# The front stage of a two-layer decoder kernel: the last batch's group norm and output ahead of queries and value turns, the first head pairs ahead of the first keys, one exponential per head's decays

## The chip, the core and the metric

The kernel runs on one core of a Trainium2 chip. The metric is the time of one execution on the device, in microseconds; the time before is the median of three runs. A profile of one execution is taken beside them, with a record of nearly every instruction on every engine: TensorE (PE for its products, PEld for its weight loads), VectorE (DVE), ScalarE (ACT), GpSimd (POOL) and the DMA queue that SyncE (SP) issues.

## What is computed

Two decoder layers with post-norm over x (4 batches of 256 tokens, width 256). Only the first part of layer 0 is touched by the change: a retention with 16 heads of 16, and the preparation of the attention that follows it.

```python
q, k, v = heads((x @ Wq + bq) * scaling), heads(x @ Wk + bk), heads(x @ Wv + bv)
D = jnp.where(causal, jnp.exp(decay[:, None, None] * diff_c), 0.0)
ret = jnp.einsum('bhid,bhjd->bhij', q, k) * D[None]
ret = ret / jnp.clip(jnp.abs(ret.sum(-1, keepdims=True)), 1.0, None)
g = group_norm(jnp.einsum('bhij,bhjd->bhid', ret, v)) * gn_w + gn_b
x = layernorm(x + (silu(x @ Wg + bg) * g) @ Wo + bo)
# the attention after it: q from this x; k, v from a memory of 4 x 512 tokens
q, k, v = fq_sym(q, axis=-1), fq_sym(k, axis=-1), fq_sym(v, axis=2)   # rounded to 8 bits
```

A key or query is scaled by the largest absolute value of its own head and token, a value by the largest of its channel over all 2048 memory tokens. Everything after that (the attention, a mixture of experts, a time mix, a memory read, a feed-forward stage) is the same code before and after.

## The kernel before

`front` (line 149) is one block in which each engine has its own list of instructions, in the order written, with semaphores between them. It handles the four batches one after the other (`for i in range(B)`), and in each of them eight pairs of heads (`for p in range(NP)`).

TensorE (from line 505) turns the batch's x (`turn_x`, 516), projects queries and keys (`project`, 529) and values and gates (`values_gates`, 541). For each pair it makes the scores (`scores`, 556 and 558), VectorE multiplies them with the decays D (`decayed`, 822), and TensorE multiplies the result with the values (`values`, 571). ScalarE copies each four heads out (`heads`, 441), TensorE turns them back (`turn_second` and `turn_first`, 577 and 583), VectorE divides by the clipped row sums (`normalise`, 829 to 835, with the gate's sum at its end). The group norm follows on VectorE (`center`, `squares`, 840 to 846), its power of -0.5 on GpSimd (`group_rstd`, 359 and 360), then `group_scale` and `gated` (850 to 856). TensorE turns the result (`turn_gated`, 595), ScalarE copies it (`post`, 437), TensorE multiplies with Wo (`output`, 607), VectorE adds the residual that GpSimd has made (`residual`, 354) and takes the statistics (`layer_stats`, 862 to 869), GpSimd takes the power (`ln_rstd`), VectorE normalises (`layer_norm`, 874). In batches 1 to 3 the group norm and output of the batch before lie between the pairs of heads; those of the last batch come after the loop.

Between the pairs lies the work for the attention. The memory of a batch is turned (`turn_memory`, 624), the keys (`keys`, 635) and values (`memory_values`, 644) are made from it, VectorE rounds the keys and splits them in three bf16 parts (`take_keys`, `largest_keys`, `round_keys`, `scale_keys`, `first_part`, `other_parts`), TensorE turns them (`turn_keys`, 666). The memory of batch 0 is done ahead of the loop, and VectorE rounds its keys before the first decayed pair. For the queries the normed x is turned (`turn_query_x`, 674), multiplied (`queries`, 681), taken, scaled, rounded and staged on VectorE (`take_queries` 938, `largest_queries`, `round_queries`, `stage_queries` 956), and turned (`turn_queries`, 695) and copied (`queries_turned`, 455). Batches 0 and 1 of them are handled within batch 3, the rest after the loop. There too VectorE takes the largest values (`value_scales`, 927), rounds them (`value_integers`, 933 and 934), and TensorE turns the integers (`turn_values`, 710).

The decays: for each head ScalarE writes exp(decay x distance) twice, 256 wide and again 128 wide for the second half (`decays`, 392 and 393), and GpSimd masks the first 128 columns of both (371). VectorE's list begins with a wait for all ten bias rows.

The order of the tail in TensorE's list before:

```python
            turn_query_x(2, pS[:, 0, :])
            turn_queries(0)
            queries(2, pS[:, 1, :])
            turn_queries(1)
            for k in range(NV):
                turn_values(k)
            turn_queries(2)
            turn_gated(B - 1)
            output(B - 1)
```

## Time and profile before

| | us |
|---|---|
| median of three runs | 948.62 (949.21, 942.64, 948.62) |
| the profiled execution, whole | 942.95 |
| its span, first to last instruction | 940.8 |
| front stage, first product to last copy of turned queries | 6.31 to 224.77 |

In the timeline a row gives the start and the time of an instruction, or of several alike run together (x4), its engine, the line of the kernel, what it writes and reads, and in brackets how long the engine stood before it and what ended that. In the windows a row gives, for one stretch of time, each engine's busy time with its instructions, the TensorE clock that was granted as a share of full speed (1.00 is 2.4 GHz, 0.50 is 1.2 GHz), the DMA engines' share and the rate. The front stage is followed by the attention, which starts at 225 us.

### The profile page before, as it was taken

The numbers are of one execution on the slowest core, as the hardware profiler recorded it, in microseconds if no ns is written. First come the engines' busy times: TensorE is split into PE (matmuls) and PEld (weight loads), VectorE is DVE, ScalarE is ACT, GpSimd is POOL, SyncE is SP. The second block draws the span as 40 slices with busy tenths as digits, with TensorE's granted clock in tenths as the row PEclk, the third lists the DMA queues.
The fourth block names the chain that finished last, engine by engine and source line by source line (L and its number), as shares of the span: only waits on it lengthen the run. The fifth ranks groups of instructions, "written<-read, shape, count | busy, mean of one in ns | idle before, by whom it ended". The sixth has DMA issues, their size and how long they took to land. (4 is left out here: it accounts for less than half of the span.)

```text
span 940.8 us, 14701 instructions
## 1 busy us (share of the span) xinstructions
PE 709.1 (75%) x4937; PEld 418.3 (44%) x4979; DVE 720.2 (77%) x1556; ACT 467.7 (50%) x554; POOL 323.0 (34%) x224
## 2 busy tenths in 40 slices
PE   6899998446777767667667747999998976949653
PEld 5677766332233333333323326565565643626312
DVE  1758769945999999999999953577686848656397
ACT  7143142253888888788878861323232312023471
POOL 3102212300777877677767773000000002110002
PEclk9799999785777887778877777899999967979797
DMA  8000003000555555555545552500000000000001
GB/s 243 27 24 2 1 1 112 1 1 4 110 107 107 103 105 105 96 101 110 103 93 104 105 90 95 186 1 0 1 0 1 0 1 1 1 0 1 1 0 45
DMA packets 153559, 51.37 MB, mean 55 GB/s; under 512 B 137662, under 2 KB 152602, under 8 KB 153498
## 3 DMA queue, kind: packets, MB, share of 16 engines
q1 hardware_dynamic: 152954, 50.11, 24.8%
q8 instruction: 29, 0.48, 0.2%
q10 hardware_dynamic: 544, 0.52, 0.2%
q14 instruction: 32, 0.26, 0.1%
HBM read 16.01 MB, written 1.05 MB: 18 GB/s over the span
## 5 line engine op out<-in xcount | busy, mean ns | idle before, releaser
L1185 DVE TENSOR_SCALAR_CACHE_REDUCE att_sc<-att_pS 128x1024 f32<-128x1024 f32 x256 | 310.1, 1215 | 5.5 <-ACT att_pr L1242 2.3
L1242 ACT ACTIVATE att_pr<-att_sc,att_nb,sq_all 128x2048 uint8<-128x2048 f32 x128 | 268.0, 2094 | 53.2 <-DVE att_nb L1197 53.0
L1123 POOL CAST att_pt<-att_pk 128x2048 bf16<-128x2048 uint8 x128 | 242.2, 1893 | 110.3 <-DMA att_pk<-att_pr 108.5
L1145 PE MATMUL att_pS<-kT,qT 128*128 128x512 bf16 x470 | 189.5, 487 | 95.5 <-DVE att_sc L1185 85.6
L1145 PEld LDWEIGHTS att_pS<-kT,qT 128*128 (+1 forms) x512 | 31.2, 102 | 182.3 <-issue 124.4
L1156 PEld LDWEIGHTS att_pO<-V,att_pt 128*128 128x128 bf16 x2048 | 76.3, 102 | 54.2 <-issue 28.8
L1433 POOL TENSOR_SCALAR rstd<-mv 128x2 f32<-128x2 f32 (+1 forms) x22 | 5.5, 249 | 269.0 <-DVE mv L1425 269.0
L1156 PE MATMUL att_pO<-V,att_pt 128*128 128x16 bf16 x2048 | 74.1, 173 | 8.6 <-POOL att_pt L1123 8.6
L1664 ACT ACTIVATE moe_h<-moe_pU,bcol 128x512 f32<-128x512 f32 x32 | 22.0, 687 | 93.2 <-PE moe_pU L1584 93.2
L1584 PE MATMUL moe_pU<-moe_xT,wup 128*128 128x512 f32 x128 | 62.7, 616 | 0.0
L1607 PE MATMUL moe_pE<-wdn,moe_hh 128*128 128x256 f32 x192 | 46.6, 386 | 1.6 <-DVE moe_xt L1752 1.6
L1733 DVE SCALAR_TENSOR_TENSOR moe_az<-moe_pZ,bcol,moe_h 128x512 f32<-128x512 f32 x32 | 24.0, 750 | 30.0 <-ACT moe_tz L1680 29.8
L1607 PEld LDWEIGHTS moe_pE<-wdn,moe_hh 128*128 128x128 f32 x192 | 36.8, 194 | 18.7 <-issue 12.7
L441 ACT ACTIVATE fr_oF<-fr_pA 128x256 f32<-128x256 f32 x16 | 6.2, 386 | 65.5 <-PE fr_pA L571 65.5
L822 DVE TENSOR_TENSOR fr_ret<-fr_pS,qT 128x768 f32<-128x768 f32 x32 | 30.6, 955 | 7.3 <-PE fr_pS L556 6.7
L1592 PE MATMUL moe_pZ<-moe_h,wsw 128*128 128x512 f32 x64 | 34.1, 615 | 2.2 <-DVE moe_az L1733 2.1
L1584 PEld LDWEIGHTS moe_pU<-moe_xT,wup 128*128 128x128 f32 x128 | 24.7, 199 | 21.7 <-issue 20.8
L1752 DVE SCALAR_TENSOR_TENSOR moe_xt<-moe_pE,moe_w,moe_xt 128x256 f32<-128x256 f32 x80 | 33.2, 477 | 0.6
L1680 ACT ACTIVATE moe_tz<-moe_pZ,moe_bswh 128x512 f32<-128x512 f32 x32 | 22.0, 687 | 21.7 <-PE moe_pZ L1592 21.7
L571 PE MATMUL fr_pA<-fr_ret,fr_vext 128*32 128x128 f32 x384 | 27.8, 281 | 4.6 <-DVE fr_ret L822 4.5
L359 POOL TENSOR_SCALAR fr_vs<-fr_vs 128x32 f32<-128x32 f32 x4 | 1.2, 309 | 82.7 <-DVE fr_vs L846 82.7
L455 ACT ACTIVATE qT<-fr_pS 128x1024 bf16<-128x1024 bf16 x16 | 15.5, 1041 | 23.5 <-PE fr_pS L695 23.3
(287 smaller groups left out, 1226.6 us busy)
## 6 DMA issues: line engine op xcount, KB each, us to landing
wdn<-in_ctx SPq DMA_DIRECT2D x4, 512.0 KB, 5.4
att_pk<-att_pr SPq DMA_TRANSPOSE x128, 3.1
ffn_wf<-in_L_ffn_w_gating SPq DMA_DIRECT2D x2, 1024.0 KB, 5.9
mem<-in_ctx SPq DMA_DIRECT2D x4, 512.0 KB, 9.3
ffn_wf<-in_L_ffn_w_linear SPq DMA_DIRECT2D x1, 1024.0 KB, 9.5
out<-X SPq DMA_DIRECT2D x4, 256.0 KB, 2.1
X<-in_x SPq DMA_DIRECT2D x1, 768.0 KB, 6.4
wup<-in_L_ffn_Wup SPq DMA_DIRECT2D x2, 384.0 KB
```

The costliest lines, as they stand in the source:

```text
L571: last = nc.tensor.matmul(pF[o, min(part, 1), :], vext[:, part // 2, h, :], r, start=(part < 2), stop=(part != 1))
L822: nc.vector.tensor_tensor(out=ret[:, p % 2, :, :], in0=pS[:, 2 * (p % 2):2 * (p % 2) + 2, 0:S + P], in1=D[:, h:h + 3:2, :], op=ALU.mult).t ...
L1123: nc.gpsimd.tensor_copy(pt[:, r, :].rearrange("p (j b q) -> p j b q", b=2, q=P), pk[:, r, :, :].bitcast(U8).rearrange("p j (q b) -> p j b ...
L1145: last = nc.tensor.matmul(pS[:, half, n * 512:(n + 1) * 512], qT[:, h, bass.ds((2 * i + c) * P, P)], kT[:, h // 2, k0:k0 + 512], start=Tru ...
L1156: last = nc.tensor.matmul(pO[:, c, h * HD:(h + 1) * HD], pt[:, u % R, k * P:(k + 1) * P], V[:, k, h * HD:(h + 1) * HD], start=(k == 0), st ...
L1185: nc.vector.tensor_scalar(sc[:, r, half * HK:(half + 1) * HK], pS[:, half, :], 1.0, None, ALU.mult, ALU.max, accum_out=mx[:, r, half:half ...
L1242: nc.scalar.activation(pr[:, r, :], sc[:, r, :], ACT.Exp, bias=nb[:, r:r + 1], scale=sq[:, bass.ds(gu, 1)], accum_out=den[:, c, h:h + 1]). ...
L1584: last = nc.tensor.matmul(pU[:, k % 2, :], wup[:, c, n, :], xT[:, it % 2, c, :], start=(c == 0), stop=(c == EC - 1))
L1592: nc.tensor.matmul(pZ[:, :], wsw[:, min(n, N), :], h0[:, k % 3, :], start=True, stop=True).then_inc(s_z, 1)
L1607: last = nc.tensor.matmul(o, hh[:, k % 4, t * P:(t + 1) * P], wdn[:, n, :], start=True, stop=True)
L1733: nc.vector.scalar_tensor_tensor(out=az[:, k % 2, :], in0=pZ[:, :], scalar=bcol[:, BSW + min(n, N):BSW + min(n, N) + 1], in1=h0[:, k % 3, ...
L1752: ins = nc.vector.scalar_tensor_tensor(out=x, in0=o, scalar=w[:, it % 2, t, n:n + 1], in1=x if n else X[:, ch * CT + t, :], op0=ALU.mult, ...
```

## The change

On SP the loads of the bias columns move ahead of the memory, and three of the bias rows (values, gates, memory keys) ahead of the memory's weights, with a semaphore of their own. ScalarE makes one exponential per head, GpSimd masks the first 128 columns only, in two halves of heads, and VectorE copies them to the second place (`decays_again`). TensorE starts with the scores of batch 0 right after its values and gates; keys(0), memory_values(0) and turn_memory(1) move between the pairs of heads, as do VectorE's operations on the first keys. The largest values are taken batch by batch (`largest_values`, into the new `vpart`), and the rounding is split in `round_values`, at the end of batch 2, and `value_integers`, in the tail. The gate's sum leaves `normalise` as `gate`. After the loop the last batch's group norm, turn and output go ahead of the turns of queries 2 and of the values, which use the banks of pA (`abank`) in place of pY; GpSimd's list follows. Lines at the ends of the diff's pieces are context; new tiles and semaphores are left out.

```diff
+FIRST_ROWS = ("L0_attn_bv", "L0_attn_bg", "L0_xattn_bk")
+HALVES = (range(H // 2), range(H // 2, H))
 def pair(p):
...
         sp.dma_start(wqkvg[:, m, :, :], fm(d[name])).then_inc(s_wqk[m], 16)
-    sp.dma_start(mem, tok(d["ctx_2048"][0])).then_inc(s_mem, 16)
-    fetch(sp, kvw["first_loads"])
     for m, name in enumerate(("L0_attn_bq", "L0_attn_bk")):
...
             sp.dma_start(dst, d[name][c * P:(c + 1) * P].unsqueeze(1)).then_inc(s_b, 16)
+    sp.dma_start(mem, tok(d["ctx_2048"][0])).then_inc(s_mem, 16)
+    def bias_rows(names, done):
+        for name in names:
+            src = d["L0_xattn_bkv"][0:E] if name == "L0_xattn_bk" else d[name]
+            sp.dma_start(rows[:, ROW[name], :], src.partition_broadcast(P)).then_inc(done, 16)
+    bias_rows(FIRST_ROWS, s_rows[0])
+    fetch(sp, kvw["first_loads"])
     sp.dma_start(X[:, 2:NT, :], x_d[:, 2:NT, :]).then_inc(s_x[1], 16)
-    for name, i in ROW.items():
-        src = d["L0_xattn_bkv"][0:E] if name == "L0_xattn_bk" else d[name]
-        sp.dma_start(rows[:, i, :], src.partition_broadcast(P)).then_inc(s_rows, 16)
+    bias_rows([name for name in ROWS if name not in FIRST_ROWS], s_rows[1])
     sp.dma_start(wo[:, :, :], fm(d["L0_attn_Wo"])).then_inc(s_wo, 16)
...
     nc.gpsimd.memset(g["brow"][:, :], 0.0).then_inc(s_zero, 1)
+    nc.gpsimd.memset(kst[:, :, :, 3 * HD:64], 0.0)
+    nc.gpsimd.memset(qst[:, :, :, :], 0.0).then_inc(s_z, 1)
...
-    pool.wait_ge(s_D, 2)
-    for c0 in (0, S):
-        nc.gpsimd.affine_select(out=D[:, :, c0:c0 + P], in_=D[:, :, c0:c0 + P], compare_op=ALU.is_ge, fill=0.0,
-                                base=0, pattern=[[0, H], [1, P]], channel_multiplier=-1).then_inc(s_Dm, 1)
-    nc.gpsimd.memset(kst[:, :, :, 3 * HD:64], 0.0)
-    nc.gpsimd.memset(qst[:, :, :, :], 0.0).then_inc(s_z, 1)
+    for n, hs in enumerate(HALVES):
+        pool.wait_ge(s_D, n + 1)
+        nc.gpsimd.affine_select(out=D[:, hs[0]:hs[-1] + 1, 0:P], in_=D[:, hs[0]:hs[-1] + 1, 0:P], compare_op=ALU.is_ge, fill=0.0,
+                                base=0, pattern=[[0, H // 2], [1, P]], channel_multiplier=-1).then_inc(s_Dm, 1)
     pool.wait_ge(s_x[1], 16)
-    pool.wait_ge(s_rows, 16 * len(ROWS))
+    pool.wait_ge(s_rows[1], 16 * (len(ROWS) - len(FIRST_ROWS)))
     residual(0)
...
         group_rstd(i)
-        ln_rstd(i)
-        if i + 1 < B:
+        if i + 1 < B - 1:
+            ln_rstd(i)
             residual(i + 1)
+        elif i + 1 == B:
+            ln_rstd(i - 1)
+            residual(i)
+            ln_rstd(i)
...
         for h in heads:
-            nc.scalar.activation(D[:, h, 0:S], diff[:, :], ACT.Exp, scale=decay[:, h:h + 1])
-            last = nc.scalar.activation(D[:, h, S:S + P], diff[:, 0:P], ACT.Exp, scale=decay[:, h:h + 1])
-        last.then_inc(s_D, 1)
+            last = nc.scalar.activation(D[:, h, 0:S], diff[:, :], ACT.Exp, scale=decay[:, h:h + 1])
+        return last
...
         act.wait_ge(s_vtp, k + 1)
-        nc.scalar.activation(V[:, 4 * k:4 * k + 4, :], yb(k % 2).rearrange("p (j e) -> p j e", j=4), ACT.Copy).then_inc(s_vt, 1)
+        nc.scalar.activation(V[:, 4 * k:4 * k + 4, :], abank(k % 2).rearrange("p (j e) -> p j e", j=4), ACT.Copy).then_inc(s_vt, 1)
...
     act.wait_ge(s_dist, 1)
-    decays(range(H // 2))
+    decays(HALVES[0][:5])
     x_turned(0)
+    decays(HALVES[0][5:]).then_inc(s_D, 1)
     memory_turned(0)
-    decays(range(H // 2, H))
+    decays(HALVES[1]).then_inc(s_D, 1)
     act.wait_ge(s_bq, 1)
...
     heads(B - 1, HG - 1)
-    query_x(2, pS[:, 0, :])
     queries_turned(0)
     queries_turned(1)
+    post(B - 1)
+    query_x(2, pS[:, 0, :])
     for k in range(NV):
...
     queries_turned(2)
-    post(B - 1)
     query_x(3, pS[:, 0, :])
...
         else:
-            pe.wait_ge(s_vt, NV - 1)
+            pe.wait_ge(s_gT, B - 1)
         for c in range(EC):
...
         else:
-            pe.wait_ge(s_vt, NV)
+            pe.wait_ge(s_y, B - 1)
         for t in range(2):
...
         if k < 2:
-            pe.wait_ge((s_gT, s_y)[k], B - 1)
+            pe.wait_ge(s_at, B)
         else:
...
             for c in range(EC):
-                last = nc.tensor.transpose(yb(k % 2)[:, (j * EC + c) * P:(j * EC + c + 1) * P],
+                last = nc.tensor.transpose(abank(k % 2)[:, (j * EC + c) * P:(j * EC + c + 1) * P],
                                            vi[:, c, k0:k0 + 2 * P - 1:2], identb[:, :])
...
     project(0)
-    keys(0)
     values_gates(0)
-    memory_values(0)
-    pe.wait_ge(s_x[1], 16)
-    pe.wait_ge(s_wo, 16)
-    pe.wait_ge(s_w, kvw["loaded"])
     for i in range(B):
-        if i + 1 < B:
-            turn_memory(i + 1)
         if i:
+            if i + 1 < B:
+                turn_memory(i + 1)
             values_gates(i)
...
                 scores(i, p + 1)
-            if p == 1:
+            if i == 0 and p == 0:
+                keys(0)
+            if i == 0 and p == 1:
+                memory_values(0)
+                turn_memory(1)
+            if p == (1 if i else 2):
                 if i + 1 < B:
...
                 pe.wait_ge(s_gT, B - 2)
+                pe.wait_ge(s_w, kvw["loaded"])
                 queries(0, pY[:, 0, :])
...
                 turn_keys(i, 0)
+                if i == 0:
+                    pe.wait_ge(s_x[1], 16)
                 if i + 1 < B:
...
                 turn_second(i, p // 2 - 1)
-        if i:
-            output(i - 1)
+        if i == 1:
+            pe.wait_ge(s_wo, 16)
         if i + 1 < B:
+            if i:
+                output(i - 1)
             project(i + 1)
-        turn_first(i)
+            turn_first(i)
+    turn_first(B - 1)
+    output(B - 2)
+    turn_queries(0)
+    turn_queries(1)
+    turn_gated(B - 1)
     turn_query_x(2, pS[:, 0, :])
-    turn_queries(0)
+    output(B - 1)
     queries(2, pS[:, 1, :])
-    turn_queries(1)
     for k in range(NV):
...
     turn_queries(2)
-    turn_gated(B - 1)
-    output(B - 1)
     turn_query_x(3, pS[:, 0, :])
...
+    def decays_again(n):
+        hs = HALVES[n]
+        dve.wait_ge(s_Dm, n + 1)
+        chain(nc.vector.tensor_copy(D[:, hs[0]:hs[-1] + 1, S:S + P], D[:, hs[0]:hs[-1] + 1, 0:P]))
     def normalise(i):
...
         nc.vector.tensor_tensor(out=att[:, :, :, :], in0=A[:, :, :, 0:HD], in1=spread(rs), op=ALU.mult).then_inc(s_at, 1)
+    def gate(i):
         dve.wait_ge(s_gt, i + 1)
...
+    def largest_values(i):
+        dve.wait_ge(s_vf, EC * (i + 1))
+        chain(nc.vector.tensor_reduce(out=vpart[:, :, i], in_=vf[:, :, i * MEM:(i + 1) * MEM], axis=AX.X, op=ALU.max,
+                                      apply_absolute_value=True))
     def value_scales():
-        dve.wait_ge(s_vf, EC * B)
-        chain(nc.vector.tensor_reduce(out=vmax[:, :], in_=vf[:, :, :], axis=AX.X, op=ALU.max, apply_absolute_value=True))
+        chain(nc.vector.tensor_reduce(out=vmax[:, :], in_=vpart[:, :, :], axis=AX.X, op=ALU.max))
         chain(nc.vector.tensor_scalar(vmax[:, :], vmax[:, :], 1.0 / 127.0, 1e-8, ALU.mult, ALU.max))
...
-    def value_integers():
+    def round_values():
         for c in range(EC):
             chain(nc.vector.tensor_scalar(vf[:, c, :], vf[:, c, :], vrec[:, c:c + 1], MAGIC, ALU.mult, ALU.add))
+    def value_integers():
+        dve.wait_ge(s_vgp, B)
         nc.vector.tensor_scalar(vi, vf[:, :, :], MAGIC, None, ALU.subtract).then_inc(s_vi, 1)
...
-    dve.wait_ge(s_rows, 16 * len(ROWS))
-    take_keys(0)
+    dve.wait_ge(s_rows[0], 16 * len(FIRST_ROWS))
     values_gates(0)
-    largest_keys()
-    round_keys()
-    scale_keys()
+    decays_again(0)
     dve.wait_ge(s_z, 1)
-    dve.wait_ge(s_Dm, 2)
     for i in range(B):
         for p in range(NP):
+            if i == 0 and p == 4:
+                decays_again(1)
             decayed(i, p)
-            if p == 0:
+            if i == 0 and p == 0:
+                take_keys(0)
+                largest_keys()
+            if i == 0 and p == 1:
+                round_keys()
+                scale_keys()
+            if p == (0 if i else 2):
                 first_part(i)
...
                 center(i - 1)
-            if p == 2:
-                if i:
-                    squares(i - 1)
-                if i + 1 < B:
-                    take_keys(i + 1)
+            if p == 2 and i:
+                squares(i - 1)
+            if p == (2 if i else 3) and i + 1 < B:
+                take_keys(i + 1)
             if p == 3:
...
             if p == 4:
+                if i == 0:
+                    dve.wait_ge(s_rows[1], 16 * (len(ROWS) - len(FIRST_ROWS)))
                 if i + 1 < B:
...
             scale_keys()
-        else:
-            largest_queries(1)
-        if i:
-            layer_stats(i - 1)
-        normalise(i)
-        if i + 1 < B:
+            if i:
+                layer_stats(i - 1)
+            normalise(i)
+            gate(i)
+            if i == 0:
+                largest_values(0)
+                largest_values(1)
+            elif i == 1:
+                largest_values(2)
+            else:
+                largest_values(3)
+                value_scales()
+                round_values()
             values_gates(i + 1)
-        if i:
-            layer_norm(i - 1)
+            if i:
+                layer_norm(i - 1)
+    normalise(B - 1)
     center(B - 1)
     squares(B - 1)
+    gate(B - 1)
+    layer_stats(B - 2)
+    largest_queries(1)
     round_queries()
-    value_scales()
-    value_integers()
+    stage_queries(1)
     group_scale(B - 1)
     gated(B - 1)
-    stage_queries(1)
+    layer_norm(B - 2)
+    value_integers()
+    layer_stats(B - 1)
     take_queries(2, pS[:, 1, :])
     largest_queries(2)
+    layer_norm(B - 1)
     round_queries()
     stage_queries(2)
-    layer_stats(B - 1)
     dve.wait_ge(s_w, kvw["loaded"])
...
         nc.vector.tensor_scalar(wp[:, c, :], wp[:, c, :], vmax[:, c:c + 1], None, ALU.mult)
-    layer_norm(B - 1)
     take_queries(3, pS[:, 1, :])
```

## Rows read from the trace of the kernel before

**Rows 1.** The page, busy time of the engines (us, share of span, instructions).
```profile
PE 709.1 (75%) x4937; PEld 418.3 (44%) x4979; DVE 720.2 (77%) x1556; ACT 467.7 (50%) x554; POOL 323.0 (34%) x224
```

**Rows 2.** Windows: stretch, length, busy time by engine, PEclk, DMA share, GB/s.
```profile
29.30:31.90 2.60, 0.02 (x2) 0.00 (x0) 2.53 (x4) 0.00 (x0) 0.00 (x0) 0.66 0.53 176
31.90:41.20 9.30, 9.29 (x36) 6.96 (x36) 4.39 (x5) 0.00 (x0) 0.00 (x0) 0.55 0.00 0
...
61.90:98.40 36.50, 34.85 (x282) 26.47 (x281) 27.59 (x41) 11.89 (x22) 7.45 (x5) 1.00 0.06 16
...
137.80:165.10 27.30, 24.77 (x239) 19.04 (x237) 23.34 (x41) 6.17 (x10) 5.66 (x2) 1.00 0.35 97
```

**Rows 3.** Timeline of VectorE where batch 2 ends and batch 3 begins.
```profile
137.19 0.68 DVE L835 SCALAR_TENSOR_TENSOR fr_gt<-fr_gt,fr_gp 128x512 f32<-128x512 f32 x1
...
141.14 0.69 DVE L813 TENSOR_TENSOR fr_vext<-fr_pA,rows 128x512 f32<-128x512 f32 x1 [3.27 <-issue]
```

**Rows 4.** Timeline of the start: start us, us, engine, line, operation.
```profile
2.75 0.47 SPq L310 DMA_DIRECT2D wdn<-in_ctx  x1
...
5.44 1.13 SPq L315 DMA_DIRECT2D fr_bq<-in_L_attn_bq  x2
...
9.82 2.18 PE L624 MATMUL fr_pY<-ident,wdn 128*128 128x128 f32 x8 [2.43 <-DMA wdn<-in_ctx]
...
11.80 4.24 PE L529 MATMUL fr_pS<-fr_xT,fr_wqkvg 128*128 128x256 f32 x16
...
19.33 3.62 PE L541 MATMUL fr_pA<-fr_wqkvg,fr_xT 128*128 128x256 f32 x16
```

**Rows 5.** Timeline of the tail, from the last copy of heads on.
```profile
165.83 0.39 ACT L441 ACTIVATE fr_oF<-fr_pA 128x256 f32<-128x256 f32 x1
...
167.56 0.69 DVE L862 TENSOR_TENSOR fr_y<-fr_pY,fr_xr 128x512 f32<-128x512 f32 x1 [0.80 <-PE fr_pY L607]
...
169.24 0.16 DVE L829 TENSOR_SCALAR fr_rs<-fr_pA 128x32 f32<-128x32 f32 x1
...
170.40 1.26 POOL L354 TENSOR_TENSOR fr_xr<-X,rows 128x512 f32<-128x512 f32 x1
170.66 1.55 DVE L835 SCALAR_TENSOR_TENSOR fr_gt<-fr_gt,fr_gp 128x512 f32<-128x512 f32 x1
172.25 0.73 DVE L874 TENSOR_SCALAR X<-fr_y,mv,rstd 128x256 f32<-128x256 f32 x2
...
175.28 0.69 DVE L846 TENSOR_REDUCE fr_vs<-fr_y 128x32 f32<-128x512 f32 x1
...
203.86 1.99 PE L607 MATMUL fr_pY<-fr_wo,fr_gT 128*128 128x256 f32 x8 [1.26 <-ACT fr_gT L437]
...
210.93 3.68 PE L681 MATMUL fr_pS<-wqx,fr_xq 128*128 128x256 f32 x8 [0.69 <-ACT fr_xq L445]
...
214.65 0.69 DVE L938 TENSOR_TENSOR fr_qf<-fr_pS,rows 128x512 f32<-128x512 f32 x1 [5.12 <-PE fr_pS L681]
...
218.78 0.77 DVE L956 COPY fr_qst<-fr_qi 128x384 bf16<-128x384 bf16 x4
...
222.83 1.94 ACT L455 ACTIVATE qT<-fr_pS 128x1024 bf16<-128x1024 bf16 x2 [0.21 <-PE fr_pS L695]
```

**Rows 6.** Groups by line and form, 0 to 225 us: count | busy us, mean ns | idle before.
```profile
L392 ACT ACTIVATE qT<-fr_diff,fr_decay 128x256 f32<-128x256 f32 x16 | 8.0, 497 | 1.6 <-DMA fr_decay<-in_L_attn_decay 1.6
...
L393 ACT ACTIVATE qT<-fr_diff,fr_decay 128x128 f32<-128x128 f32 x16 | 6.2, 390 | 0.0
...
L927 DVE TENSOR_REDUCE fr_vmax<-fr_vf 128x2 f32<-128x4096 f32 x1 | 4.4, 4419 | 0.0
...
L933 DVE TENSOR_SCALAR fr_vf<-fr_vf,fr_vrec 128x2048 f32<-128x2048 f32 x2 | 2.6, 1286 | 0.1
```

**Rows 7.** Timeline of batch 1: GpSimd's power and a VectorE operation within it.
```profile
76.82 5.46 POOL L360 TENSOR_TENSOR fr_vs<-fr_vs,neghalf 128x32 f32<-128x32 f32 x1
...
79.25 1.23 DVE L922 TENSOR_TENSOR fr_kst<-wup,fr_kst 128x1024 bf16<-128x1024 f32 x1
```

More of the change, by code:

```diff
@@ L214, in front @@
         vmax = sb("vmax", [P, EC])
+        vpart = sb("vpart", [P, EC, B])
         vrec = sb("vrec", [P, EC])
@@ L229, in front @@
         sbank = lambda k: pS[:, k, :].bitcast(BF16)
+        abank = lambda k: pA[:, k, :].bitcast(BF16)
         s_dl = sem("decay_loaded")
@@ L236, in front @@
         s_wo = sem("output_weights_loaded")
-        s_rows = sem("bias_rows_loaded")
+        s_rows = [sem("first_bias_rows_loaded"), sem("bias_rows_loaded")]
         s_mem = sem("memory_loaded")
```

## The prediction

> **What bounds the kernel.** I read the page's busy shares first, then the windows by stretch, then the timeline of the front stage, which is the only function that the diff touches (from the start to about 225 us of the 940.8). On the page no engine is full: TensorE 75%, VectorE 77% [rows 1], an average over stages that is no use for this change. The windows split the front stage into three parts with different limits. In the middle batches TensorE is the bound: 34.85 us busy of 36.50, at full clock [rows 2]. In the last batch it is VectorE: 23.34 us busy of 27.30, and 3.27 of the 3.96 idle lie in one gap at its beginning [rows 2, 3]. At the two ends neither is. At the start TensorE runs without a break from 9.82 us, stands for 2.60 us (29.30 to 31.90) until VectorE hands over the first decayed pair, and for the 9.30 us after it the granted clock is 0.55, so mostly its lower level of 1.2 GHz [rows 2, 4]. At the end, from 166 to 224.8 us, the engines hand one thing to the next: group norm, its power on GpSimd, gate, turn, output, layer norm, queries, turn [rows 5]. The chain of waits printed by the profile reaches back only to the feed-forward stage, so the chain in the front stage has to be followed, and every microsecond it loses shifts all that follows.
>
> **The start.** Removed: 16 narrow exponentials of 0.39 us, 6.2 us of ScalarE [rows 6]; the copies that replace them are two on VectorE, of 128x1024 elements. No row has that copy; a 128x2048 scalar operation took 1.29 us, so half of it is 0.64, and a 128x1024 operation with two inputs took 1.23 [rows 6, 7]. I take 0.7, the single-input row being the nearer. The first copy sits between the gate sum and the first decayed product and is covered by keys(0), 3.6 us of TensorE that now stand there (its 16 products have the shape of the value and gate products, 3.62 us [rows 4]). Without that cover it would cost 0.7. The second falls before pair 4 and is covered by the batch's TensorE work. The masks on GpSimd are half as wide as before, and the memsets move ahead of them into time in which GpSimd only waits; nothing is queued behind them that anybody needs sooner.
>
> TensorE's total work up to the end of batch 0 stays the same: keys(0), memory_values(0) and turn_memory(1) move from before the first scores to between them. So the gain is what TensorE loses there now: 2.6 us of standing, plus 9.30 x (1 - 0.55) = 4.2 us of low clock that followed it [rows 2]. Taken off it are new waits. The first scores are followed by a wait for the value and gate sums, two additions of the shape of the y add, 0.69 us each [rows 5], less some 0.7 in which scores(0, 0) still runs: 0.7 us. The loads of four bias columns now go ahead of the memory load on SP's queue: two of them took 1.13 us, so the load issued at 2.75 goes 2.3 us later [rows 4]. It took 7.07 us until TensorE could start on it, much longer than its 0.47 us of issue, so it was mostly waiting behind the loads ahead of it; I take 0.8 us later, bounds 0 and 2.3. Behind it on TensorE are project(0) and the value and gate products. Against it, turn_memory(0) no longer waits for the turned x, which is ready earlier by ScalarE's shorter list: 0.4 back, net 0.4. SP's queue also has three bias rows ahead of the key and value weights, and those are wanted only at keys(0), near 22 us; they are issued near 8 us, so about 14 us of room. ScalarE could be late with the queries and keys: after the memory is turned come eight exponentials of 0.50 and six copies that I put at 0.5 [rows 6], 7.0 us, against project(0) and the products, 4.24 + 3.62 = 7.9 us on TensorE; a wait of 0 to 0.5, I take 0. The memory turn of batch 1 waits inside the loop for ScalarE's copy of the values: 0.6 with the smaller hand-overs. Gain at the start: 2.6 + 4.2 - 0.7 - 0.4 - 0.6 = 5.1 us, bounds 3.1 and 5.9.
>
> **The join of batches 2 and 3.** The largest absolute value and the rounding of the memory's values leave the tail for the ends of batches 0 to 2. Batches 0 and 1 take two and one quarter of the 4.42 us reduction, 2.2 and 1.1 us [rows 6], and VectorE stands 3.27 us there in each, while TensorE makes the next values and gates (the same gap comes three times; one of them is shown [rows 3]). Batch 2 takes a quarter (1.1), three small operations (0.6) and the two roundings (2.6): 4.3 us and the gaps between, where 3.27 are free [rows 3, 6]. So the first sum of batch 3 is 1.2 us late, and batch 3 is bound by VectorE: all of it passes through. Loss 1.2 us, bounds 0.5 (the other 0.7 us idle in that batch soak it up) and 1.5.
>
> **The tail.** I follow the new order from one event both kernels have, the copy of the last head group at 166.22 us (on the old time axis) [rows 5]. Turning it is five products; eight wider ones take 2.0 at 203.86, so 0.75. Normalise, center and squares: the old sequence from 169.24 to 175.97 is 6.73, less the gate 1.55 and the layer norm 0.7 inside it, so 4.5; done at 171.5. Then two things run side by side. GpSimd's power takes 5.46 [rows 7] and some 0.3 for the small operation ahead of it: 177.3. VectorE does the gate 0.7, layer_stats(2) 1.7 (167.56 to 169.24), and largest, round and stage of queries 1, which are the 4.9 from 214.65 to 219.55 less the 0.7 of taking: 4.2. That ends at 178.1, just behind the power, so VectorE is the later of the two. Scale and gate are four operations of 0.69, 2.8, plus 0.9, because GpSimd's residual(3) now falls there: beside the old residual at 170.40 the gate took 1.55 in place of 0.68 [rows 3, 5]. Gated at 181.8. On TensorE turn_queries(1) stands ahead of turn_gated(3); paced by ScalarE's copies it takes the 5.2 us from 219.55 to 224.77, so ScalarE is free for post(3) at 183.3, later than the gate's turn; post 0.7 (a copy of half that width took 0.39), output(3) 2.0 as at 203.86 [rows 5], queries(2) 2.0: 188.0. The value integers on VectorE (2.6 at most) are done by 185 and hidden, layer_stats(3) lies beside queries(2). Then take to stage 4.9 with layer_norm(3) 0.7 inside: 193.6. turn_queries(2) 5.2, ScalarE's copy 0.6: 199.4. queries(3): 2.0 at full clock as at 203.86, 3.68 at the low one as at 210.93 [rows 5]; I take the second, since it was this group that was slow, after a TensorE that had worked little: 203.1. Take to stage 4.9, turn 5.2: 213.2, against 224.77. Gain 11.6 us. If queries(3) is fast too it is 13.3, and 14.2 if residual(3) meets nothing; if output(3) and queries(2) are also at the low clock, 8.2.
>
> **Sum.** -5.1 + 1.2 - 11.6 = -15.5 us; bounds -10.1 (3.1 less 1.2 and 8.2) and -19.6. The profiled execution took 942.95, so 927.4 by its level. The three timed runs are 949.21, 948.62 and 942.64: one at that level and two 6 us above, and the trace does not say why. A median of new runs may fall on either; I add 2.6 and say 930.0.
>
> A rule that speaks against the tail. The power took 5.46 us from 76.82, and in it the two-input operation at 79.25 took its usual 1.23 us [rows 7]: GpSimd's power does not hold VectorE. The Trainium skill (SBUF — State Buffer, "Who interferes with whom") says that a VectorE instruction with two SBUF inputs contends with a GpSimd instruction that reads SBUF, and that the loser is blocked for the whole instruction. By it the rounding of queries 1 would wait for the power's end at 177.3 and all behind it would be 1.7 us later; by the row it costs nothing, and the sum goes by the row. The residual beside the gate [rows 5] agrees with the rule.
>
> **Rivals.** First, the start gives nothing: the memory load lands 2.3 us later, and TensorE's small waits in batch 0 bring the low clock again as the 2.60 us did [rows 2]. Then 942.95 + 1.2 - 11.6 = 932.5, as a median 935. For it: the first wait after the scores has no row in batch 0. Against: batches 1 and 2 have such waits and kept clock 1.00 [rows 2]. Second, the tail's TensorE work stays at the low clock throughout: gain 8.2, so 930.8, as a median 933.4. For it: TensorE stands from 173 to 178 on the old axis, before turn_queries(1); against: in the old tail the clock came back while it turned queries. Third, the power blocks two-input operations: the rounding of queries 1, due at 171.5 + 0.7 + 1.7 + 1.7 = 175.6, starts at 177.3 and all behind it is 1.7 later, so 929.1, as a median 931.7. Against it [rows 7]. Fourth, both ends fail together: 935.9 and, in an upper run, 942, no change that can be told. Fifth, slower: the low clock does not end after 9 us but holds through batches 0 and 1, in which TensorE is the bound. Each microsecond there costs 0.45 [rows 2]; it decides from 34 us (15.5 / 0.45), and over some 70 us it would cost 32: 959. Against: the same work with the same short waits ran at 1.00 from 61.90 on.
>
> **Chances.** Forecast 0.60, start lost 0.14, slow tail 0.13, blocked by the power 0.05, both ends 0.05, slower 0.03. One per cent, 9.5 us, is about what a measurement of this kernel can tell from no change. Faster by more than that means below 939.1: the first four cases but for a part of the second in an upper run, 0.87; within 1% 0.10; slower 0.03. The range takes the bounds 923 and 933 with the spread of the runs: 921 to 939.
>
> **What would show it.** First decayed pair before 24 us (now 30.90, when TensorE had stood); granted clock 1.00 through batch 0, keys(1) in 3.7 us; turn_first(0) some 5 us earlier. Batch 3's first sum near 1.2 us late against its product. In the tail, the power directly behind squares and about 5.5 us after the turn of the last heads, output(3) before the value turns, the last turn of queries some 47 us after the last head copy in place of 58.6. The forecast is wrong if TensorE stands at keys(0) for weights, if the clock falls in batch 0, or if output(3) waits long behind turn_queries(1).

## The result, and the profile after

The changed kernel takes 932.37 us (median of four runs, 929.18 to 933.10) against 948.38 for the kernel before beside it (942.64 to 949.21): a ratio of 0.9836, 95% interval 0.9813 to 0.9859. The forecast was 930.0 in a range of 921 to 939. The profiled execution took 929.18, its span is 927.5; that of before took 942.95 with 940.8.

The page hardly moves: TensorE is busy 702.8 us against 709.1, VectorE 722.2 against 720.2 [rows 1]. The first line of the page of after:

```profile
PE 702.8 (76%) x4937; PEld 418.3 (45%) x4979; DVE 722.2 (78%) x1562; ACT 463.1 (50%) x538; POOL 322.1 (35%) x224
```

What moved is read from the windows. These cut the changed front stage at events that every variant has: the first decayed product, the first sums of batches 1, 2 and 3, the end of the last head copy, the end of the last copy of turned queries (columns as in [rows 2]):

```profile
21.71:62.41 40.70, 39.54 (x292) 28.84 (x291) 29.10 (x37) 13.78 (x24) 1.29 (x1) 1.00 0.19 58
62.41:98.89 36.48, 34.85 (x282) 26.50 (x284) 28.82 (x43) 11.91 (x21) 7.88 (x5) 1.00 0.01 2
98.89:140.44 41.55, 38.05 (x280) 28.34 (x280) 32.62 (x49) 10.82 (x19) 7.85 (x5) 0.92 0.00 1
140.44:167.33 26.89, 23.80 (x215) 17.73 (x215) 23.40 (x39) 7.28 (x12) 5.66 (x2) 0.87 0.36 98
167.33:212.29 44.96, 25.27 (x209) 20.92 (x209) 28.97 (x69) 20.64 (x23) 9.63 (x7) 0.77 0.00 0
```

In the profile of before the same cuts lie at 30.90, 67.58, 104.04, 141.14, 166.22 and 224.77 us. So the sum of batch 1 comes 5.17 us earlier, batch 1 lasts as long as it did (36.48 against 36.46), batch 2 is 4.45 longer, batch 3 is 1.81 longer, and the tail is 13.59 shorter. What lies behind the front stage is 0.8 shorter (715.2 against 716.0), 714 to 719 in the other profiles. Batches 2 and 3 were not forecast so: their granted clock is 0.92 and 0.87, where before had 1.00. A stretch at 0.50 in the middle of a batch is called a fall below. The one in batch 2, its first, second and last window of 1 us (length, TensorE's busy time, granted clock, DMA):

```profile
102.00:103.00 1.00, 1.00 (x14) 0.54 0.00 0
103.00:104.00 1.00, 1.00 (x6) 0.50 0.00 0
...
108.00:109.00 1.00, 1.00 (x4) 0.55 0.00 0
```

**The start.** The timeline around the first pair, TensorE's lines and then VectorE's:

```profile
10.16 1.97 PE L638 MATMUL fr_pY<-ident,wdn 128*128 128x128 f32 x8 [2.67 <-DMA wdn<-in_ctx]
11.92 4.32 PE L543 MATMUL fr_pS<-fr_xT,fr_wqkvg 128*128 128x256 f32 x16
...
19.62 0.70 PE L572 MATMUL fr_pS<-fr_qs,fr_ks 32*128 32x256 f32 x4
...
21.22 0.70 PE L572 MATMUL fr_pS<-fr_qs,fr_ks 32*128 32x256 f32 x4 [0.68 <-DVE fr_gp L836]
...
20.99 0.68 DVE L850 COPY qT<-qT 128x1024 f32<-128x1024 f32 x1
21.71 0.96 DVE L843 TENSOR_TENSOR fr_ret<-fr_pS,qT 128x768 f32<-128x768 f32 x1
```

The memory's turn starts 0.34 later than in [rows 4], the wait for the two sums is 0.68, the new copy takes 0.68, the first decayed product starts at 21.71, and batch 0 runs at clock 1.00.

**The join of batches 2 and 3**, VectorE's line of the rounding and the two it delays, and last the same scores in the profile of before:

```profile
137.80 2.61 DVE L967 TENSOR_SCALAR fr_vf<-fr_vf,fr_vrec 128x2048 f32<-128x2048 f32 x2
140.44 0.69 DVE L834 TENSOR_TENSOR fr_vext<-fr_pA,rows 128x512 f32<-128x512 f32 x1
...
141.83 0.70 PE L572 MATMUL fr_pS<-fr_qs,fr_ks 32*128 32x256 f32 x4 [1.90 <-DVE fr_vext L834]
...
142.53 0.70 PE L558 MATMUL fr_pS<-fr_qs,fr_ks 32*128 32x256 f32 x4 [0.63 <-DVE fr_vext L813]
```

The 3.27 us idle of [rows 3] are full, and TensorE waits 1.90 behind the first scores, where it waited 0.63.

**The tail**, the answers to [rows 5]:

```profile
166.94 0.39 ACT L454 ACTIVATE fr_oF<-fr_pA 128x256 f32<-128x256 f32 x1
...
172.13 0.69 DVE L876 TENSOR_REDUCE fr_vs<-fr_y 128x32 f32<-128x512 f32 x1
172.74 0.68 DVE L865 SCALAR_TENSOR_TENSOR fr_gt<-fr_gt,fr_gp 128x512 f32<-128x512 f32 x1
...
173.58 5.43 POOL L372 TENSOR_TENSOR fr_vs<-fr_vs,neghalf 128x32 f32<-128x32 f32 x1
176.85 0.69 DVE L920 TENSOR_TENSOR fr_qf<-fr_qf,fr_qrec 128x512 f32<-128x512 f32 x1
...
180.45 1.33 POOL L366 TENSOR_TENSOR fr_xr<-X,rows 128x512 f32<-128x512 f32 x1
180.66 1.66 DVE L885 TENSOR_TENSOR fr_att<-fr_att,rows 128x512 f32<-128x512 f32 x1
...
185.07 1.99 PE L621 MATMUL fr_pY<-fr_wo,fr_gT 128*128 128x256 f32 x8 [0.41 <-ACT fr_gT L450]
...
200.14 1.99 PE L695 MATMUL fr_pS<-wqx,fr_xq 128*128 128x256 f32 x8 [1.52 <-ACT fr_xq L458]
...
210.35 1.94 ACT L468 ACTIVATE qT<-fr_pS 128x1024 bf16<-128x1024 bf16 x2 [0.21 <-PE fr_pS L709]
```

The power starts directly behind the squares, the output product of batch 3 stands at 185.07, 18.1 us behind the start of the last head copy (38.0 in [rows 5]), and the last queries are made at full clock in 1.99 us, where before took 3.68.

### The profile page after: what moved, and what is told of

Read it like the earlier page. It is cut to its first block and busy times, and to the rows that moved or that the text cites. A ratio compares the mean times of both kernels' runs of the same rounds, so it can differ in the third digit from the quotient of the medians.

```text
span 927.5 us, 14693 instructions
## 1 busy us (share of the span) xinstructions
PE 702.8 (76%) x4937; PEld 418.3 (45%) x4979; DVE 722.2 (78%) x1562; ACT 463.1 (50%) x538; POOL 322.1 (35%) x224
## 5 line engine op out<-in xcount | busy, mean ns | idle before, releaser
L1198 PE MATMUL att_pS<-kT,qT 128*128 128x512 bf16 x470 | 182.8, 471 | 101.5 <-DVE att_sc L1238 91.3
L572 PE MATMUL fr_pS<-fr_qs,fr_ks 32*128 32x256 f32 x128 | 24.0, 452 | 3.8 <-DVE fr_vext L834 3.2
```

Of the source, the lines that this page charges most:

```text
L572: last = nc.tensor.matmul(pS[:, 2 * (p % 2) + b, 0:S], k[:, 0:P], q, start=True, stop=True)
L1198: last = nc.tensor.matmul(pS[:, half, n * 512:(n + 1) * 512], qT[:, h, bass.ds((2 * i + c) * P, P)], kT[:, h // 2, k0:k0 + 512], start=Tru ...
```

## The experiments

Two questions were open. Do the parts add up as forecast? And why did batches 2 and 3 grow by more than the 1.2 us of the join: through the change, or as something that both kernels have in some executions? The second matters, since runs of the kernel before differ by 6 us among themselves.

**1. The changed kernel again, unaltered** (no edit).

> The changed kernel once more, unaltered. In its first profile the granted clock fell to its lower level in batch 2 (102 to 109 us) and in batch 3 (143 to 150 us), which the kernel before does not show there; by the trace this cost 3.2 and 1.8 us. Theory P (the change's waits make it): the clock falls at the same two places again. Theory C (the fall meets one of several short waits by chance of its phase): the low stretches lie elsewhere, or are missing, with the same instructions and the same waits. Time 929 to 933 us; the last copy of turned queries ends at 212 us by P, and anywhere from 207 to 214 by C.

Measured: 931.70 us (928.97 to 933.37, five runs; before beside it 947.81). In its profile batch 2 lasts 38.37 us and the clock there is 1.00; batch 3 lasts 28.65 with a fall. Same program, same waits, another pattern of falls: they are no fixed part of the change. The last queries, too, came out the other way, at the lower clock. The windows of batches 2 and 3, the two waits around batch 2's first pair, behind which no fall came this time (run 7 shows them in the first profile), and the last queries:

```profile
99.90:138.27 38.37, 34.86 (x280) 26.16 (x280) 32.52 (x49) 10.83 (x19) 7.86 (x5) 1.00 0.00 1
138.27:166.92 28.65, 25.57 (x215) 18.87 (x215) 23.39 (x39) 7.28 (x12) 5.66 (x2) 0.82 0.33 92
...
101.29 0.70 PE L572 MATMUL fr_pS<-fr_qs,fr_ks 32*128 32x256 f32 x4 [0.63 <-DVE fr_vext L834]
...
102.76 0.85 PE L585 MATMUL fr_pA<-fr_ret,fr_vext 128*32 128x128 f32 x12 [0.54 <-DVE fr_ret L843]
...
199.70 3.78 PE L695 MATMUL fr_pS<-wqx,fr_xq 128*128 128x256 f32 x8 [0.75 <-ACT fr_xq L458]
```

**2. The start alone**, the order of the tail (ScalarE's part of it shown) and the largest value and the rounding as before:

```diff
+            query_x(2, pS[:, 0, :])
             queries_turned(0)
             queries_turned(1)
-            post(B - 1)
-            query_x(2, pS[:, 0, :])
...
             queries_turned(2)
+            post(B - 1)
```

> The kernel before with the start's part of the change alone (order of loads, one exponential, scores ahead of the first keys); tail, values and their rounding as before. If the parts add up as the account of the two traces has it, turn_first(0) ends at 56.9 us in place of 62.1, VectorE's rounding does not lengthen the join, and the time is 5.2 us below before: 943 where before is 948.4. Rival: what the start gains is taken back by the clock or by waits in the batches after it, and the time is within 1.5 us of before.

Measured: 944.02 us (938.58 to 944.91), ratio 0.9949 [0.9917, 0.9981], so 3.8 us gained. VectorE's idle 3.27 us ahead of the first sums are there as in [rows 3], and yet the clock falls in batches 2 and 3 (40.34 and 27.06 us). So the falls come without the steps that the change puts into the joins.

**3. The tail and the joins alone**, the start as before (TensorE's part of it, by its core):

```diff
             project(0)
+            keys(0)
             values_gates(0)
+            memory_values(0)
...
             for i in range(B):
+                if i + 1 < B:
+                    turn_memory(i + 1)
                 if i:
-                    if i + 1 < B:
-                        turn_memory(i + 1)
                     values_gates(i)
...
-                    if i == 0 and p == 0:
-                        keys(0)
-                    if i == 0 and p == 1:
-                        memory_values(0)
-                        turn_memory(1)
```

> The kernel before with the tail's part alone (last batch's group norm and output first, values' largest and rounding at the ends of batches). Account by parts: +1.2 us at the join of batches 2 and 3, 13.6 us less from the last copy of heads to the last turned queries (58.6 to 45), so 12.4 below before: 936. Rival: part of the 13.6 us came from a good clock in that one profile (queries(3) at full speed), and the tail is 11.6, so 10.4 below before: 938.

Measured: 935.98 us (933.36 to 936.78), ratio 0.9871 [0.9845, 0.9896], so 11.8 us gained. With the 3.8 of the start that is 15.6; both together gained 16.1 beside the same runs of before. The two parts add up to within 0.5. Within each of them no run separates the steps, except for runs 4 and 6.

**4. The rounding of the values moved** from the join to the gap ahead of the last group norm:

```diff
                         value_scales()
-                        round_values()
...
+            round_values()
             normalise(B - 1)
```

> The changed kernel with one move: the two roundings (2.61 us) leave the end of batch 2 for the 2.90 us in which VectorE waits for the last heads to be turned. Theory: the overrun at the join, 1.2 us, is on the path and goes away, the roundings are hidden in their new place, so 1.2 us less than the changed kernel; VectorE waits about 1.4 us before batch 3's first sum and the roundings end before normalise(3) can begin. If the longer wait of TensorE there (1.90 us against 0.63) is what brought the low clock in batch 3, another 1.8 us less. Rival: batch 3 has room that the overrun only uses up, no gain.

Measured: 932.16 us (929.58 to 932.89), ratio 0.9828 [0.9805, 0.9851]; nothing against run 1 in the median. The profile does show the overrun gone: with a fall in each, batch 2 lasts 40.30 us against 41.55 in the first profile of after, and the tail is no longer than in run 1 (46.74 against 46.72, both with the last queries at the lower clock). Five runs that scatter over 3.3 us can't tell a gain of 1.25. VectorE again waits, 1.42 us, ahead of batch 3's first sum, and the fall in batch 3 is there all the same (28.65 us), so it does not need the longer wait of 1.90 us.

**5. The kernel before again, unaltered.**

> The kernel before, unaltered, for a second profile of it. Its first profiled execution took 942.95 us and its granted clock was 1.00 in batches 1 to 3; the other runs lie at 948 to 949. Theory (the spread is the clock of batches 2 and 3): an execution of 947 to 949 us shows stretches of 6 to 12 us at a clock near 0.5 in batch 2 and batch 3, which make these two batches 2 to 3 us longer each than the 36.5 us and the 29 us of the first profile, and an execution near 943 us shows none. Rival: a slow execution has a clock of 1.00 in batches 1 to 3, and its 5 to 6 us lie elsewhere (in the start, the tail or behind the front).

Measured: 947.64 us (942.38 to 948.99, ten runs, two of them near 942.5). The profiled execution took 947.62; its windows, cut at the same events:

```profile
30.90:66.73 35.83, 33.99 (x254) 25.44 (x256) 19.56 (x25) 11.32 (x20) 0.00 (x0) 0.90 0.06 21
66.73:103.20 36.47, 34.89 (x282) 26.51 (x284) 27.59 (x42) 11.91 (x21) 7.88 (x5) 1.00 0.01 2
103.20:143.54 40.34, 37.35 (x274) 27.97 (x276) 28.32 (x44) 10.82 (x19) 7.84 (x5) 0.92 0.00 1
143.54:170.61 27.07, 25.48 (x226) 19.05 (x227) 24.79 (x44) 7.27 (x12) 5.66 (x2) 0.87 0.35 98
```

In the first profile of before the last two were 37.10 and 25.08. That is 3.24 and 1.99 us more, together 5.2; the spans differ by 5.1 (945.9 and 940.8), so the other stretches nearly cancel. By these two profiles the usual run of before has the falls and the quick one has not, and the profile on which the forecast was built was a quick one. Run 9 tests this.

**6. Two exponentials per head again**, both halves masked, no copy on VectorE:

```diff
-                    last = nc.scalar.activation(D[:, h, 0:S], diff[:, :], ACT.Exp, scale=decay[:, h:h + 1])
+                    nc.scalar.activation(D[:, h, 0:S], diff[:, :], ACT.Exp, scale=decay[:, h:h + 1])
+                    last = nc.scalar.activation(D[:, h, S:S + P], diff[:, 0:P], ACT.Exp, scale=decay[:, h:h + 1])
...
-                chain(nc.vector.tensor_copy(D[:, hs[0]:hs[-1] + 1, S:S + P], D[:, hs[0]:hs[-1] + 1, 0:P]))
```

> The changed kernel with one of its parts undone: each head's decays take two exponentials on ScalarE again, both halves of the pairs are masked by GpSimd, and VectorE's copy of the decays is gone. The prediction put the value of this part at the first scores: 16 exponentials of 0.29 us, 4.6 us of ScalarE's time, of which what lies ahead of the queries' and keys' copies counts. Theory: the first decayed product starts 1 to 2.5 us later than 21.71 us and the whole is 1 to 2 us slower, near 933.5. Rival (ScalarE's exponentials lie in its waits for loads, and the copy on VectorE costs what they cost): within 0.5 us of the changed kernel, near 932.

Measured: 932.44 us (929.54 to 933.33), ratio 0.9827 [0.9781, 0.9872]: no difference. ScalarE does begin the queries' copies later, at 18.05 us and not 15.85, but the first decayed product starts at 21.81 and not 21.71:

```profile
20.56 0.68 DVE L839 TENSOR_TENSOR fr_gp<-fr_pA,rows 128x512 f32<-128x512 f32 x1
21.81 0.96 DVE L846 TENSOR_TENSOR fr_ret<-fr_pS,qT 128x768 f32<-128x768 f32 x1 [0.57 <-PE fr_pS L573]
```

VectorE waits 0.57 us for the scores where the copy of 0.68 stood: what the later scores cost, the missing copy gives back. The expectation's 0.29 us is how far one narrow exponential pushes the next one back (5.05 to 5.35 in this trace); each takes 0.39 [rows 6], since the next begins before it has ended. This part of the change is worth nothing that these runs can show. The start's gain comes from the order of the loads and of the first pairs, and no run tells these two apart.

**7. TensorE kept busy in its waits at the joins.** The lines around batch 2's first pair, of the changed kernel, show what precedes a fall: two short waits, and then products that take up to twice as long (scores 1.23 us in place of 0.70; the 16 key products 5.90, where 16 products of that shape take 3.72 at full clock).

```profile
98.72 0.70 PE L572 MATMUL fr_pS<-fr_qs,fr_ks 32*128 32x256 f32 x4
...
100.28 0.70 PE L572 MATMUL fr_pS<-fr_qs,fr_ks 32*128 32x256 f32 x4 [0.63 <-DVE fr_vext L834]
...
101.74 1.22 PE L585 MATMUL fr_pA<-fr_ret,fr_vext 128*32 128x128 f32 x12 [0.54 <-DVE fr_ret L843]
102.89 1.23 PE L572 MATMUL fr_pS<-fr_qs,fr_ks 32*128 32x256 f32 x4
...
104.47 5.90 PE L649 MATMUL fr_pY<-wkv,wdn 128*128 128x256 f32 x16
```

The edit fills them, and the wait ahead of the values and gates, with transposes that nobody reads (the last call for the first pair of batches 1 to 3 alone):

```diff
+            def keep_busy(n, place):
+                for _ in range(n):
+                    nc.tensor.transpose(place, ident[:, :], ident[:, :])
...
             def values_gates(i):
                 if i:
+                    keep_busy((0, 6, 6, 13)[i], spare)
                     pe.wait_ge(s_at, i)
...
                 scores(i, 0)
...
+                    keep_busy((0, 5, 5, 15)[i], spare)
                 pe.wait_ge(s_v, i + 1)
...
+                        keep_busy(4, pF[:, 0, :])
                     values(i, p)
```

> The changed kernel with transposes of the identity, whose results nobody reads, in TensorE's waits where batches 1, 2 and 3 are joined: 6, 6 and 13 ahead of the values and gates, 5, 5 and 15 behind the first scores, 4 ahead of the first values; 0.11 us each, as long as the waits that the profile shows (0.75 to 1.62, 0.63 to 1.90 and 0.54 us). Theory (the clock falls in batches 2 and 3 after these waits): the clock stays at 1.00 from 63 to 165 us, batch 2 is some 3 us and batch 3 some 2 us shorter, and the time is 927 to 928. Rival (the falls have nothing to do with these waits): they are there as before, and the time is 932, or up to 1 us more where a transpose delays the work behind it.

Measured: 925.88 us (925.61 to 927.99), ratio 0.9773 [0.9729, 0.9816], 6 us under the changed kernel (931.7 in run 1; 932.44 in run 6, measured beside it). No fall is left:

```profile
62.52:99.53 37.01, 36.67 (x297) 28.04 (x299) 28.82 (x42) 11.92 (x21) 7.89 (x5) 1.00 0.00 1
99.53:137.90 38.37, 37.96 (x307) 29.04 (x308) 32.53 (x50) 10.84 (x19) 7.88 (x5) 1.00 0.00 1
137.90:162.98 25.08, 22.74 (x231) 17.30 (x229) 23.30 (x39) 7.29 (x12) 5.66 (x2) 1.00 0.37 105
```

Batch 2 is 3.18 us and batch 3 is 1.81 us shorter than in the profile of after; batch 1, which had no fall, pays 0.53 for the transposes. What stays of batch 2's growth, 38.37 against 37.10, is the 1.27 of the join.

**8. The same at the joins and in the tail, with the rounding moved as in 4**:

```diff
             turn_queries(0)
+            keep_busy(45, pS[:, 0, 0:P])
             turn_queries(1)
...
+            keep_busy(18, pS[:, 0, 0:P])
             turn_queries(2)
...
+            keep_busy(5, pS[:, 1, 0:P])
             queries(3, pS[:, 1, :])
+            keep_busy(36, pS[:, 0, 0:P])
             turn_queries(3)
```

> The same, with VectorE's rounding of the values in the gap ahead of batch 3's group norm (so 5 instead of 15 transposes behind batch 3's first scores), and with such transposes in the tail as well: 45 ahead of the second batch's queries' turns, 18 ahead of the third's, 5 ahead of the last queries, 36 ahead of the last turns. Theory (TensorE's waits bring its clock down): the clock stays at 1.00 from 63 us to the front's end, the last queries take 1.9 and not 3.8 us, the overrun of 1.2 us at the last join is gone, and the time is 924 to 926. Rival: the falls remain, and the time is that of the changed kernel, 931 to 932.

Measured: 926.46 us (925.59 to 928.60), ratio 0.9770 [0.9728, 0.9812]: a miss, not better than 7. The tail lasts 45.03 us (44.67 in 7). The clock still fell from 177 to 184, where TensorE had stood 2.10 us behind the 45 transposes, and the output product met it (3.08 us, not 1.99):

```profile
168.80 5.08 PE L549 MATMUL fr_pS<-ident 128*128 128x128 f32 x45
175.98 1.07 PE L716 MATMUL fr_pS<-identb,fr_qst 128*128 128x128 bf16 x16 [2.10 <-DVE fr_qst L1009]
...
181.51 3.08 PE L628 MATMUL fr_pY<-fr_wo,fr_gT 128*128 128x256 f32 x8
```

**9. The kernel before with the transposes at the joins**, nothing of the change (the edit of 7 with 5 behind batch 3's scores).

> The kernel before, with the same transposes of the identity in TensorE's waits at the joins of the batches (6, 6 and 13 ahead of the values and gates, 5 each behind the first scores, 4 ahead of the first values), and nothing of the change. Theory (the 5 to 6 us between this kernel's quick and its usual runs are the falls of the clock in batches 2 and 3, and these waits bring them): all runs lie at 942 to 943, none at 947 to 949. Rival (the spread has another cause, or the waits of the kernel before count for nothing): runs at 947 to 949 stay the most.

Measured: 943.21 us (939.48 to 944.79, ten runs), ratio 0.9954 [0.9933, 0.9975]; none of the ten above 944.8, where 14 of the 17 runs of the plain kernel beside it were above 946. The runs scatter more than the 942 to 943 that was expected, but the upper group is gone. The windows have clock 1.00 and the lengths of the first profile, with 0.5 us more in batch 1 for the transposes:

```profile
67.58:104.58 37.00, 36.71 (x297) 28.05 (x299) 27.58 (x42) 11.92 (x21) 7.90 (x5) 1.00 0.00 1
104.58:141.68 37.10, 36.69 (x296) 27.95 (x298) 28.23 (x44) 10.83 (x19) 7.87 (x5) 1.00 0.00 1
141.68:166.76 25.08, 23.61 (x235) 17.93 (x236) 24.32 (x42) 7.29 (x12) 5.67 (x2) 1.00 0.37 105
```

**10. Only the waits behind the scores filled** (7 without its first call).

> The changed kernel with the transposes behind the first scores and ahead of the first values alone; the waits ahead of the values and gates (0.82, 0.75 and 1.62 us) stay empty. If the waits behind the scores bring the falls: no falls in batches 2 and 3, 926. If those ahead of the values and gates do: falls as in the changed kernel, 931 to 932. If both are needed, falls in one of the two batches: 928 to 930.

Measured: 928.31 us (927.36 to 929.27), ratio 0.9804 [0.9767, 0.9840]. By the time alone the third case would fit; the windows decide for the first: no falls in batches 1 to 3 (batches 2 and 3 last 38.36 and 25.09 us, clock 1.00). The waits ahead of the values and gates may stay empty. The time is 1.3 us above that of run 12, and the runs of the two overlap. In the profiled executions the difference is not from these batches: the start was 1 us later (first decayed product at 23.34 against 22.38), and the last queries took 3.66 us where run 12's took 1.99.

**11. The transposes at the joins, with the rounding moved as in 4**, and **12. the kernel of 7 again** beside it.

> The changed kernel with the transposes at all joins (5 behind batch 3's first scores) and with VectorE's rounding of the values in the gap ahead of batch 3's group norm; none in the tail. Theory (the overrun of 1.2 us at the last join costs time once the clock no longer covers it): 1.2 us under the kernel with the transposes alone, 924.7. Rival (the rounding only changes places with another wait of VectorE): the same, 926.

> The changed kernel with the transposes at the joins, unaltered, beside the others of this call: 926 again (925.6 to 928.0 so far), 22.5 us under the kernel before's usual runs and 16.5 us under its quick ones.

Measured: 927.50 us (923.49 to 928.52) and 927.04 (925.41 to 928.00), ratios 0.9788 [0.9758, 0.9818] and 0.9790 [0.9761, 0.9818]: no gain from the move that can be told. In the windows of run 11 batch 2 is back at 37.10 and the tail is longer:

```profile
100.76:137.86 37.10, 36.69 (x296) 27.94 (x298) 29.95 (x48) 10.83 (x19) 7.87 (x5) 1.00 0.00 1
137.86:162.94 25.08, 22.85 (x232) 17.25 (x232) 24.39 (x40) 7.29 (x12) 5.67 (x2) 1.00 0.38 105
162.94:210.30 47.36, 27.67 (x209) 22.46 (x209) 30.38 (x71) 20.64 (x23) 9.65 (x7) 0.72 0.00 1
```

The 1.27 of the join are won. Of the 2.4 by which this tail is longer than run 12's 44.97, 1.8 are the last queries at the lower clock (3.78 against 1.99), which comes and goes among executions of one kernel. The other 0.6 belong to the move: the rounding, 2.61 us at 161.77, ends at 164.4, and the sum of the squares starts 5.42 us behind the last head copy, against 4.81 in run 12. So at full clock the move is worth some 0.7 us, less than these runs can tell. At full clock the rounding of 2.61 us fits whole into neither gap (1.3 us ahead of batch 3's first sum; 1.94, idle in run 12, ahead of the group norm).

The lengths beside one another (us; falls in bold), from the first sums:

| kernel | batch 1 | batch 2 | batch 3 | tail |
|---|---|---|---|---|
| before | 36.46 | 37.10 | 25.08 | 58.55 |
| before, again | 36.47 | **40.34** | **27.07** | 59.16 |
| before, filled | 37.00 | 37.10 | 25.08 | 59.01 |
| start alone | 36.47 | **40.34** | **27.06** | 59.12 |
| tail alone | 36.45 | **41.56** | **28.59** | 44.93 |
| after | 36.48 | **41.55** | **26.89** | 44.96 |
| after, again | 36.47 | 38.37 | **28.65** | 46.72 |
| rounding moved | 36.48 | **40.30** | **28.65** | 46.74 |
| two exponentials | 36.48 | **41.55** | **28.67** | 44.96 |
| after, filled (7) | 37.01 | 38.37 | 25.08 | 44.67 |
| filled, and in the tail (8) | 37.01 | 37.10 | 25.09 | 45.03 |
| filled behind the scores (10) | 37.02 | 38.36 | 25.09 | 46.63 |
| filled, rounding moved (11) | 37.02 | 37.10 | 25.08 | 47.36 |
| after, filled again (12) | 37.01 | 38.37 | 25.08 | 44.97 |

## Why the prediction was right, point by point

**The sum.** Forecast: -15.5 us at the clock of the profile of before, which had no falls. At that clock, both kernels with their waits filled, 943.21 became 927.04: -16.2 (the runs of the two don't overlap). With the falls in both, 948.38 became 932.37: -16.0. The sum held, because the falls cost both kernels about the same. That it comes within 0.7 us is in part luck: as the next points show, the start was put about 1 us too high and the tail up to 2 us too low, and the two errors nearly cancel.

**The level.** The prediction said that the trace does not tell why two of three runs lie 6 us above the third, and added 2.6, half of the difference. Runs 5 and 9 tell: falls in batches 2 and 3, in most runs. All of the 5.2 us should have been added, which gives 932.6; the measured median is 932.4. This is the term that was mis-sized. The cause could not be read from the one profile, in which the clock was 1.00; but with two of three runs in the upper group a median was more likely to fall there, and that did speak for more than half.

**The start**, -5.1 (3.1 to 5.9). The two profiles give -5.17, and that it agrees to a tenth is luck: in five profiles whose start is that of the change (after, 1, 2, 4, 6) and whose waits are not filled, batch 1's first sum lies at 62.20 to 63.43, mean 62.65; in three with the start of before (before, 3, 5) at 66.36 to 67.58, mean 66.89. So 4.2, and run 2 gained 3.8. The filled kernels have the same start: nothing is filled before the first pair, and from there to batch 1's first sum they take the same 40.70 us. With all of them the gain is 4.0 (63.08 against 67.06). The term was about 1 us too high, inside its bounds. The place was right: the low clock of the 9.30 us behind the first pair is gone. The change's own start scatters by up to 2 us (first decayed product at 21.50 to 23.42), mostly in the queries' and keys' products (4.32 us in after, 5.55 in run 1). Products of that shape take 3.72 later; the clock column reads 1.00 for these first ones in both profiles, so why they take longer stays open. Of the parts, the memory's load cost 0.34 (I took 0.8; 0.1 to 0.6 in the other profiles), the wait for the sums 0.68 (0.7), the copy 0.68 (0.7). The saved exponentials, listed as removed work, bought nothing that shows (run 6).

**The join**, +1.2 (0.5 to 1.5): 1.27 in every profile that keeps the rounding there and has no fall (38.37 against 37.10), 0 in runs 8 and 11, which move it.

**The tail**, -11.6 with the last queries at the lower clock, -13.3 with them at the full one. Measured: 58.55 to 44.96 at the full clock (-13.6) and, in run 1, to 46.72 at the lower (-11.8). The way through it was as written, step by step: the power behind the squares, VectorE's queries beside it, the residual beside the bias sum (1.66 us, 0.98 above its usual 0.68; 0.9 was taken), output(3), take to turn. Which of the two clocks the last queries meet changes from execution to execution: the full one in after and in 3, 6, 7, 8 and 12, the lower one, which the forecast took, in 1, 4, 10 and 11.

**The rivals.** Start lost: no. Slow tail: output(3) and queries(2) took 1.99 and 1.89 in after, so no; where it was slow it was the last queries alone, the case taken for the sum. Power that blocks two-input operations: no. The rounding of queries 1 ran from 176.85 in its usual 0.69 us inside the power (173.58 to 179.01). So the contention that the Trainium skill (SBUF — State Buffer, "Who interferes with whom") states for a VectorE instruction with two SBUF inputs beside a GpSimd instruction that reads SBUF did not show for this pair; it did in kind for the residual beside the bias sum above. Both ends failing together: no, by the first two. The fifth rival, low clock in batches 0 and 1: no, 1.00 in both. But its mechanism, a clock that falls behind TensorE's small waits in the middle batches, was at work in batches 2 and 3, of both kernels. The argument against it, that the same waits ran at 1.00 in the profile, rested on one execution (run 1's batch 2 and the second profile of before show both outcomes).

## What to carry to other kernels

Where the runs of a kernel differ by several microseconds, look for the granted clock of a second execution before costing anything: one profile shows one draw. Compare two kernels at one clock, for instance with both kept busy in the same waits; here the measured difference was then within 0.7 us of the forecast, with errors of 1 to 2 us in its terms that nearly cancelled. Steps moved into a gap are worth what the gap takes, and a rounding of 2.61 us that overran its gap by 1.27 cost 0.6 in the next at full clock.

## What the runs showed of the hardware

TensorE's granted clock went to 0.50, the 1.2 GHz level, around the end of the second of two short waits: from 0.25 us before it to 1.5 us behind it, as worked out from windows of 1 us. The first wait is 0.63 us (1.90 in batch 3 where the rounding stands at the join), the second 0.54, and they lie 1 us apart with 32-row score products between them. This happened in most executions and not in all: in batch 3 in seven of the eight profiles without filled waits, in batch 2 in six. In batch 1, where only the first of the two waits exists, it never fell. Each fall lasted some 7 or 10 us and cost 1.8 to 3.6.

Transposes of no use in these two waits, 9 in batch 2 and 9 or 19 in batch 3, kept the clock at 1.00 in all six profiles that had them. They cost 0.5 us in batch 1 and saved 5 in batches 2 and 3. That it is the waits, and not what the engine does between them, is shown only so far as filling them ended the falls; which of the two waits it takes was not tested. Why one execution falls and the next does not stays open, and so does the clock of the last queries, which 45 transposes earlier in the tail did not settle: there the clock fell 3 us behind their end.
